# Query and key root mean squares: a power on GpSimd in place of Ln, Exp and a Newton step

**Profiler page.** How to read it: one execution, slowest core, us unless ns; L and a number is a source line. 1 busy time by engine, 2 the same in 40 slices (tenths; PEclk the granted TensorE clock), 3 DMA queues, 4 the chain that set the end, 5 groups by cost and what they waited for, 6 DMA issues and landing times.

```text
span 59.3 us, 1206 instructions; the slowest of 8 cores (55.6 to 59.3 us)
## 1 busy us (share of the span) xinstructions
PE 47.2 (80%) x401; PEld 37.0 (62%) x403; DVE 38.5 (65%) x110; ACT 35.7 (60%) x124; POOL 21.2 (36%) x44
## 2 busy tenths in 40 slices
PE   0795430999999989998059898869999999999930
PEld 0793420937868967877049687848434467989920
DVE  0056430898899999769999999996704323634340
ACT  5312005911989999979099999199979962240200
POOL 4775100999505987027500888200700000000000
PEclk9999995555699999999999999999999999999999
DMA  0778799300000179999899999950000000000011
GB/s 0 173 250 66 162 340 383 130 8 0 0 0 6 25 122 127 312 362 271 202 318 296 265 321 359 365 207 22 3 0 0 0 0 11 0 0 0 0 44 44
DMA packets 3190, 7.70 MB, mean 130 GB/s; under 512 B 488, under 2 KB 880, under 8 KB 3184
## 3 DMA queue, kind: packets, MB, share of 16 engines
q1 hardware_dynamic: 3184, 7.62, 45.1%
HBM read 7.48 MB, written 0.14 MB: 129 GB/s over the span
## 4 chain that ended last, share of the span: by engine, by line
PE 43%; DMA 25%; ACT 14%; DVE 7%; issue 3%; SPq 3%; DVEq 0%
DMA wqk_in<-wq_T 12%; DMA probs_row<-probs_dram 11%; PE bank L438 10%; PE bank L465 7%; PE bank L482 6%; PE bank L374 6%; ACT ex L677 4%; PE bank L474 3%; PE bank L370 3%; ACT vS L612 3%; ACT AT L659 2%; DMA probs_dram<-probs_T 2%; DVE rn L781 2%; PE bank L566 2%; PE bank L499 2%
## 5 line engine op out<-in xcount | busy, mean ns | idle before, releaser
L807 DVE SCALAR_TENSOR_TENSOR sq<-probs_row,probs,tie 128x256 bf16<-128x256 f32 x16 | 8.0, 553 | 0.8 <-DMA probs_row<-probs_dram 0.8
L374 PE MATMUL bank<-wqk_hl,xT_hl 128*128 128x512 f32 x21 | 7.8, 513 | 0.0
L438 PE MATMUL bank<-vS,AT 128*128 128x128 f32 x48 | 6.2, 279 | 0.3 <-ACT AT L659 0.3
L677 ACT ACTIVATE ex<-bank,neg_max 128x64 f32<-128x64 f32 x16 | 4.8, 323 | 2.8 <-DVE neg_max L813 2.8
L314 POOL TENSOR_TENSOR wqk_hl<-wqk_in,wqk_hl 128x512 fp32r<-128x512 f32 x4 | 5.2, 1295 | 3.1 <-ACT wqk_hl L617 2.9
L938 DVE COPY hid_T<-bank 128x512 f32<-128x512 f32 x4 | 2.8, 691 | 5.4 <-PE bank L474 5.4
L438 PEld LDWEIGHTS bank<-vS,AT 128*128 128x128 f32 x48 | 5.7, 191 | 0.8 <-ACT AT L659 0.5
L374 PEld LDWEIGHTS bank<-wqk_hl,xT_hl 128*128 128x128 f32 x21 | 5.0, 243 | 2.0 <-DVE xT_hl L860 0.5
L395 PE MATMUL bank<-wvo_hl,xT_hl 128*128 128x512 f32 x12 | 3.6, 418 | 2.3 <-DVE qk L792 2.3
L792 DVE TENSOR_TENSOR qk<-bank,rn 128x512 f32<-128x512 f32 x8 | 5.3, 683 | 0.1
L617 ACT ACTIVATE wqk_hl<-wqk_in 128x512 fp32r<-128x512 f32 x4 | 2.3, 630 | 4.7 <-DMA wqk_in<-wq_T 4.7
(11 more groups left out here) (135 smaller groups left out, 115.3 us busy)
## 6 DMA issues: line engine op xcount, KB each, us to landing
w_in<-w SPq DMA_DIRECT2D x8, 512.0 KB, 13.2
probs_row<-probs_dram SPq DMA_DIRECT2D x2, 512.0 KB, 7.2
wv_in<-wv SPq DMA_DIRECT2D x2, 256.0 KB, 5.4
wo_in<-wo_T SPq DMA_DIRECT2D x2, 256.0 KB, 6.1
wqk_in<-wq_T SPq DMA_DIRECT2D x2, 256.0 KB, 7.1
wqk_in<-wk_T SPq DMA_DIRECT2D x2, 256.0 KB, 7.2
x_in<-x SPq DMA_DIRECT2D x1, 128.0 KB, 2.7
out<-res_out SPq DMA_DIRECT2D x2, 64.0 KB, 1.6
```

Of the source, the lines that this page charges most:

```text
L374: mm = pe.matmul(PJ[g][w][t][:, :], xT_hl[:, a, rows], wqk_hl[:, wi, b, cols], start=(n == 0), stop=(n == 2))
L438: mm = pe.matmul(OB[dst][:, 0:D], AT[:, g, h, blk, :], vS[:, src, g * G + h, :], start=(g == 0 and term == terms[0]), stop=(g == NG - 1 an ...
L677: ins = act.activation(ex[:, g, n, :], DB[g][:, n * C:(n + 1) * C], ACT.Exp, bias=neg_max[:, g, n:n + 1], accum_out=ssum[:, g, n:n + 1])
L807: done(f"rank{e}{t}", dve.scalar_tensor_tensor(out=sq[:, t, e, :].bitcast(bf16), in0=probs_row[:, e, :], scalar=probs[:, t, e:e + 1], in1= ...
```

**Old kernel.**

| | us |
|---|---|
| median of 2 runs | 61.39 (60.79, 62.0) |
| profiled execution, its own time | 61.04 |
| its span, slowest core | 59.3 |
| spans of the 8 cores | 55.6 to 59.3 |
| PE busy | 47.2 (80%) |
| DVE busy | 38.5 (65%) |
| ACT busy | 35.7 (60%) |
| POOL busy | 21.2 (36%) |

**Computes.**

```python
xn = _layernorm(x)                                   # (8, 256, 128)
q, k, v = xn @ Wq.T, xn @ Wk.T, xn @ Wv.T            # 8 heads of 128
q = q * rsqrt(mean(q * q, -1) + 1e-6) * qk_gain
k = k * rsqrt(mean(k * k, -1) + 1e-6)
# chunks of 64 tokens: causal softmax(q k^T / sqrt(128)) v inside a chunk,
# plus q @ state, state = state * gamma + k^T v from chunk to chunk, gamma = prod(sigmoid(xn @ Wg.T + bg))
attn = y @ Wo.T
probs = softmax(xn @ gate_w); g, m = top_k(probs.T, 64)
ffn = scatter_add(m, g * (gelu(xn[m] @ w1) @ w2))
out = x + attn + ffn
```

**Patch.** All four roots go to GpSimd: `ms` is now the mean square plus epsilon, and `rn` is `ms` to the power -1/2, the exponent read from a one-column tile `mhalf`. Ln and Exp leave ScalarE, the Newton steps leave VectorE, and so does the mean square of (1, 0), which GpSimd now makes between the value-weight passes of group 0 and `earlier(1)`. The tiles `lms`, `r0`, `ra`, `rb` are gone. VectorE's scalings wait for GpSimd's counter.

```diff
             def mean_squares(g, t):
-                pool.wait_ge(dve_step, dve_at[f"m{g}{t}k"])
-                if g == 1:
+                if (g, t) == (1, 0):
+                    pool.wait_ge(act_step, act_at["s10k"])
+                else:
+                    pool.wait_ge(dve_step, dve_at[f"m{g}{t}k"])
+                if (g, t) == (1, 1):
                     pool.wait_ge(act_step, act_at["s11q"])
-                done(f"ms{g}{t}", pool.tensor_scalar(ms[:, g, t, :], ssq[:, g, t, :], -0.5 / P, -0.5 * RMS_EPS, ALU.mult, ALU.add))
+                done(f"ms{g}{t}", pool.tensor_scalar(ms[:, g, t, :], ssq[:, g, t, :], 1.0 / P, RMS_EPS, ALU.mult, ALU.add))
+                done(f"rn{g}{t}", pool.tensor_tensor(rn[:, g, t, :], ms[:, g, t, :], bc(mhalf[:, :], P, 2 * G), ALU.pow))
...
-            done("eps2", pool.memset(eps[:, 1:2], RMS_EPS))
+            done("mhalf", pool.memset(mhalf[:, :], -0.5))
...
             mean_squares(0, 1)
             value_weights_hi(0)
             value_weights_lo(0)
+            mean_squares(1, 0)
             earlier(1)
             for g in range(NG):
                 done(f"AT{g}", pool.memset(AT[:, g, :, 0:2, :], 0.0))
...
-            def rsqrt(g, t):
-                if (g, t) != (1, 0):
-                    act.wait_ge(dve_step, dve_at[f"m{g}{t}k"])
-                if g == 1:
-                    act.wait_ge(act_step, act_at["s10k" if t == 0 else "s11q"])
-                done(f"l{g}{t}", act.activation(lms[:, g, t, :], ssq[:, g, t, :], ACT.Ln, scale=1.0 / P, bias=eps[:, 1:2]))
-                act.wait_ge(act_step, act_at[f"l{g}{t}"])
-                done(f"e{g}{t}", act.activation(r0[:, g, t, :], lms[:, g, t, :], ACT.Exp, scale=-0.5))
...
-            def root_square(g, t):
-                dve.wait_ge(act_step, act_at[f"e{g}{t}"])
-                done(f"ra{g}{t}", dve.tensor_tensor(ra[:, g, t, :], r0[:, g, t, :], r0[:, g, t, :], ALU.mult))
-
-            def root_rest(g, t):
-                r, a, b = r0[:, g, t, :], ra[:, g, t, :], rb[:, g, t, :]
...
-                done(f"rb{g}{t}", dve.tensor_tensor(b, a, ms[:, g, t, :], ALU.mult))
-                after(f"rb{g}{t}")
-                done(f"rn{g}{t}", dve.scalar_tensor_tensor(out=rn[:, g, t, :], in0=b, scalar=1.5, in1=r, op0=ALU.add,
-                                                           op1=ALU.mult))
...
             def scale(g, t, name):
-                after(f"rn{g}{t}")
+                dve.wait_ge(pool_step, pool_at[f"rn{g}{t}"])
...
-            root(0, 0)
             scale(0, 0, "q")
-            root_square(0, 1)
             scale(0, 0, "k")
-            root_rest(0, 1)
             scale(0, 1, "q")
             dve.wait_ge(act_step, act_at["s10k"])
-            done("ms10", dve.tensor_scalar(ms[:, 1, 0, :], ssq[:, 1, 0, :], -0.5 / P, -0.5 * RMS_EPS, ALU.mult, ALU.add))
             scale(0, 1, "k")
-            root(1, 0)
             scale(1, 0, "q")
             scale(1, 0, "k")
...
             ranked(1, 2)
-            root(1, 1)
             softmax_max(0)
             scale(1, 1, "q")
             scale(1, 1, "k")
```

More of the change, by code:

```diff
@@ L67, in norm_attention_and_expert_choice_ffn_kernel @@
     act_steps = ["ln_v", "rs", "wh_q0", "xT0", "xTh0", "wh_k0", "wh_q1", "wh_k1", "zexp", "gexp", "zln", "s00q", "s01q", "s00k",
[2 rows of a table removed]
[2 rows of a table added]
                  "V01", "V11", "AT0", "exp1", "ends10", "ends11", "gelu0", "gelu1", "W0", "AT1", "gelu2", "gelu3", "W1",
                  "yh0", "yh1", "yh2", "yh3", "moe_l"]
-    def root_steps(g, t):
-        return [f"{s}{g}{t}" for s in ("ra", "rb", "rn")]
     ranks = [f"rank{e}{t}" for e in range(E) for t in range(HT)]
@@ L78, in norm_attention_and_expert_choice_ffn_kernel @@
                  "z", "gmax", "zn", "gsh", "za", "gsum", "ginv", "logg", "probs", "m00q", "m01q", "m00k", "m01k"]
-    dve_steps += root_steps(0, 0) + ["n00q", "ra01", "n00k", "rb01", "rn01", "n01q", "ms10", "n01k"]
-    dve_steps += root_steps(1, 0) + ["n10q", "n10k", "decay", "m11k"] + ranks[0:1] + ["N1"] + ranks[1:2]
-    dve_steps += root_steps(1, 1) + ["max0", "n11q", "n11k"]
+    dve_steps += ["n00q", "n00k", "n01q", "n01k"]
+    dve_steps += ["n10q", "n10k", "decay", "m11k"] + ranks[0:1] + ["N1"] + ranks[1:2]
+    dve_steps += ["max0", "n11q", "n11k"]
     dve_steps += ranks[2:6] + ["inv0"] + ranks[6:] + ["max1", "hot0", "hot1", "cw00", "cw01"]
@@ L84, in norm_attention_and_expert_choice_ffn_kernel @@
                   "yl0", "yl1", "yl2", "yl3", "res0", "moe", "out0", "res1", "out1"]
-    pool_steps = ["eps", "eps2", "ident0", "ident", "causal0", "causal1", "causal2", "later0", "later", "whole0", "whole", "slot_i",
+    pool_steps = ["eps", "mhalf", "ident0", "ident", "causal0", "causal1", "causal2", "later0", "later", "whole0", "whole", "slot_i",
                   "identb", "tie0"]
-    pool_steps += ["tie1", "gain", "wl_q0", "wl_k0", "wl_q1", "wl_k1", "ms00", "ms01", "Nh0", "Nl0", "tie2", "AT0", "AT1",
-                   "ms11", "Nh1", "Nl1", "attn0",
+    pool_steps += ["tie1", "gain", "wl_q0", "wl_k0", "wl_q1", "wl_k1", "ms00", "rn00", "ms01", "rn01", "Nh0", "Nl0", "ms10", "rn10", "tie2", "AT0", "AT1",
+                   "ms11", "rn11", "Nh1", "Nl1", "attn0",
                    "xnh", "xnl", "part0", "part1", "left1", "part2", "left2", "part3", "attn1"]
@@ L120, in norm_attention_and_expert_choice_ffn_kernel @@
         eps = sb("eps", [P, 2])
+        mhalf = sb("mhalf", [P, 1])
         slot_i = sb("slot_i", [P, K], i32)
@@ L162, in norm_attention_and_expert_choice_ffn_kernel @@
         ms = sb("ms", [P, NG, HT, 2 * G])
[L163 to L166, removed]
         rn = sb("rn", [P, NG, HT, 2 * G])
@@ L683, in gelu @@
                 done(f"gelu{i}", act.activation(hid[:, i, :], UPB[i][:, :], ACT.Gelu_apprx_tanh))
-            act.wait_ge(pool_step, pool_at["eps2"])
+            act.wait_ge(pool_step, pool_at["eps"])
             act.wait_ge(dve_step, dve_at["mv1"])
@@ L705, in _ @@
             copy("pT", probs_T[:, :], PT_B, "pT")
-            rsqrt(0, 0)
             copy("N0", wvo[:, 0:GW], N_B[0][:, :], "N0")
-            rsqrt(0, 1)
             act.wait_ge(pe_step, pe_at["decay"])
@@ L713, in _ @@
             squares_accum(0, "k")
-            rsqrt(1, 0)
             act.wait_ge(pool_step, pool_at["gain"])
@@ L721, in _ @@
             squares_accum(1, "q")
-            rsqrt(1, 1)
             values(0, 0)
@@ L765, in after @@
                 dve.wait_ge(dve_step, dve_at[name])
-            def root_square(g, t):
-                dve.wait_ge(act_step, act_at[f"e{g}{t}"])
-                done(f"ra{g}{t}", dve.tensor_tensor(ra[:, g, t, :], r0[:, g, t, :], r0[:, g, t, :], ALU.mult))
-            def root_rest(g, t):
-                r, a, b = r0[:, g, t, :], ra[:, g, t, :], rb[:, g, t, :]
[L774 to L778, removed]
-                done(f"rb{g}{t}", dve.tensor_tensor(b, a, ms[:, g, t, :], ALU.mult))
-                after(f"rb{g}{t}")
-                done(f"rn{g}{t}", dve.scalar_tensor_tensor(out=rn[:, g, t, :], in0=b, scalar=1.5, in1=r, op0=ALU.add,
-                                                           op1=ALU.mult))
-            def root(g, t):
-                root_square(g, t)
-                root_rest(g, t)
             def scale(g, t, name):
                 w = "qk".index(name)
-                after(f"rn{g}{t}")
+                dve.wait_ge(pool_step, pool_at[f"rn{g}{t}"])
                 done(f"n{g}{t}{name}",
```

**Forecast.** The prediction took VectorE's chain of waits through the last root to the row maxima as the bound: 1.84 us off it, less 0.2 us for new waits, gives 61.39 - 1.6 = 59.8 us, range 58.6 to 62.2.

**Outcome.** Slower: a run takes 2.5% more time than it did.

| | before | after |
|---|---|---|
| median, us | 61.52 (10 runs, 60.56 to 62.13) | 62.61 (11 runs, 61.91 to 63.25) |
| profiled execution, its own time | 61.04 | 62.68 |
| its span, slowest core | 59.3 | 60.9 |
| spans of the 8 cores | 55.6 to 59.3 | 57.7 to 60.9 |
| DVE busy | 38.5 | 35.6 |

The kernel became slower: ratio 1.025, 95% interval 1.0185 to 1.0314. VectorE and ScalarE lost 2.9 and 0.9 us of work, GpSimd gained 6.6 us. The groups of instructions on the page after say what that work is; the columns are busy us, mean ns of one, and idle time of the engine before them.

The account below looks back on a forecast made before the run.

Parts of the forecast that it names:

- What bounds the kernel at the last root: VectorE's chain from the router-score rows through the root of group 1, tile 1, 27.15 to 28.99 us, to the row maxima.
- The gain of 1.84 us off VectorE less 0.2 us of new waits: The last root's three steps leave VectorE's chain, 1.84 us; 0.2 us lost to new waits; 1.6 us gained.
- The price of the power, 0.8 us: On GpSimd, one power estimated at 0.8 us; nearest row a two-input subtraction of 16 elements, 0.33 us.
- The third root (group 1, tile 0) at about the same time as before: Group 1's first scaling, behind three powers and both value-weight passes on GpSimd, stays at about 22.88 us.
- The clearing of the tile `AT` done near 25.5 and the fourth root ahead of the maxima, near 26.5: On GpSimd, the 1.96 us clearing moves back, ending near 25.5; the fourth root comes near 26.5, ahead of 27.15.
- No stretch of the maxima beside GpSimd's passes: VectorE's row maxima read PSUM, as the scaling does, and were expected to show no stretch like the last step's 1.12 us.
- The way to the other side, a power of 2 us and 63.2 us: GpSimd power of 2 us: third root near 26.5, group 1 slips over 3 us, about 63.2 us; slower by over 2%, chance 0.22.

**Why the prediction was wrong.**

The prediction said 59.8 us and faster. The changed kernel took 62.61 us against 61.52, ratio 1.025 with interval 1.0185 to 1.0314. The main cause is the length of the power on GpSimd: 1.63 to 1.67 us for 8 numbers per partition, four times, on an engine that works in order. With the four powers replaced by multiplications in the same places and nothing else changed, so that the roots are no roots, the kernel took 59.5 us against 61.91 for the kernel before on that chip.

- **What bounds the kernel at the last root: right.** The prediction read the chain of waits as running over VectorE's three small steps for the last root, between the ranks and the row maxima. With that one root alone moved to GpSimd the kernel took 60.37 us against 61.91 and ScalarE's first exponential came 1.43 us earlier, though the power itself took 1.67 us: it ran beside a rank and the maxima, and VectorE waited 0.22 us for it. The wait for the router rows ahead of it was there on three of the eight cores only.
- **The gain of 1.84 us off VectorE less 0.2 us of new waits, so 1.6, with the later steps earlier by nearly as much: right up to the maxima, not for what follows them.** With that root alone moved, the one-hots, which start after the last rank and for which the gather of tokens waits, came only 0.52 us earlier on the slowest core and 0.18 us by the median of the eight cores. The steps had been as long as they were beside GpSimd's value-weight subtraction: the last took 1.12 us and ended 0.03 us after it, where the same step of the other three roots took 0.17. Without them the subtraction met a rank instead, which took 1.08 us in place of 0.47. The 1.54 us by which the medians differ are thus more than the traces account for. With multiplications in place of the powers the one-hots came 1.76 us earlier on the slowest core and 1.91 us on the median core: so much the change would have gained with roots that cost almost nothing. The new waits were 0.5 us there, and 5.6 us with the powers.
- **The price of the power, 0.8 us, guessed next to a 16-number subtraction of 0.33 us: the step that failed.** It measured 1.64 us, twice that, for each of the four. Nothing led from the 0.33 us to the 0.8 us, and a subtraction is no neighbour of a power. A power takes 0.56 us for 1 number per partition and 5.41 us for 32, so about 157 ns each, while a multiplication of 8 takes 0.20 us in all. The Trainium skill, page "GPSIMD Engine Reference", section 3.1, measures a two-input addition of 2048 numbers on this engine at 4497 ns, 2.2 ns each; this trace agrees for the subtraction of 512 numbers, 1.27 us or 2.5 ns each, and the power lies some sixty to seventy times above both.
- **The third root (group 1, tile 0) at about the same time as before: missed by 2.9 us.** This is the price again, three times over. Between the first mean square and the scalings by the third root lie three powers and the cast and subtraction of the value weights on GpSimd, 8.01 us against 5.13 before. With multiplications the stretch is 3.71 us; the 4.30 us between 8.01 and 3.71 are three times the 1.45 us by which a power exceeds a multiplication.
- **The clearing of the tile `AT` done near 25.5 and the fourth root ahead of the maxima, near 26.5: missed.** The clearing ended at 28.57 and the power at 30.58, and the last scalings waited 0.55 us for it.
- **No stretch of the maxima beside GpSimd's passes: right, but the stretch moved.** The maxima took 0.69 us beside a power, and with multiplications 0.68 us beside the cast of the value weights, against 0.68 us before. The value-weight pass, 31.33 to 32.62, now met a rank, which took 1.09 us where the next ones take 0.47.
- **The way to the other side, a power of 2 us and 63.2 us: the mechanism that came true.** The prediction gave a slower kernel a chance of 0.22. It came with a power of 1.64 us, a slip of 2.9 us at the third root, and 62.61 us.

The 1.46 us by which the one-hots came later on the profiled core add up from the two traces: 2.88 us later at the scalings by the third root, less 0.82 us of waiting for the router rows that the delay filled, less 1.84 us of steps gone from VectorE, plus 0.55 us of waiting for the fourth root, plus 0.62 us for the stretched rank: 1.39. The last 0.07 us are not accounted for. On a core that did not wait for the router rows before, the 0.82 us are not there to be filled, and the median core lost 2.1 us.

What the powers cost also depends on each other. By the one-hots of the median core, the powers on group 0 alone cost 1.19 us (ratio 1.016), on group 1 alone they gain 0.32 us (0.980, from one execution against one), and all four cost 2.1 us, 1.2 us more than the two together. The line of waiting on GpSimd is the reason that the traces show: with the powers on group 0 alone the scalings by the third root start 6.59 us after the first mean square, with all four 8.01.

Not tried: another order on GpSimd, such as the clearing of AT behind the last root, or the power on another engine.

**What to carry to other kernels.**

An operation that no row of the profile has is not priced by its instruction form or by its size: ask for the operation itself, and where it has no row, put the sum to twice and four times the guess before choosing a side. Here the kernel was to be faster at 0.8 us and was slower at 1.64. When several small steps move to one in-order engine, add up their whole line up to each consumer, since a delay of the first is paid by the last; and move only those whose consumer has other work in the meantime, as the last root had here (ratio 0.980 alone, 1.025 with all four). When an instruction that another engine's work had stretched is taken away, ask what that work will meet next: here it met a rank, and part of the gain was lost.

**What the runs showed of the hardware.**

- A power on GpSimd took 560, 1019, 1635, 2893 and 5414 ns for 1, 4, 8, 16 and 32 numbers per partition. The four calls of the changed kernel took 1.63 to 1.67 us each, so the first was dearer than the rest by no more than 0.04 us.
- GpSimd held VectorE up in some pairs and not in others. A rank, which reads two tiles of SBUF, took 1.08 us when it met the value-weight subtraction and ended 0.29 us after it, and 0.47 to 0.48 us where GpSimd did nothing. Another took 1.25 us beside GpSimd's product of two tiles and ended 0.28 us after it. The Trainium skill, page "SBUF — State Buffer", section "Who interferes with whom", says that a VectorE instruction with two SBUF inputs contends with a GpSimd instruction that reads SBUF; these pairs agree. With only the last root moved to GpSimd, a rank begun at 26.97 inside a power that ran from 26.58 to 28.25 took 0.48 us, although the power reads SBUF too. There the measurement decides: the power did not hold VectorE up. Why it did not, no run here shows.
- Scalings, whose large operand lies in PSUM, took 0.68 to 0.69 us each beside GpSimd's passes as well as alone, and maxima 0.69 us beside a power and 0.67 us with GpSimd idle.
